# Bias columns first in their queue, the gate row in another bank, a token sum on GpSimd, a fifth unit bias on ScalarE

## The chip, the cores and the metric

The kernel runs on the 8 NeuronCores of one Trainium2 chip, one batch of 256 tokens on each; the cores exchange nothing. A time is the device time in microseconds (us) of the slowest core. The engines of a core are named as in the profile: PE (TensorE, matmuls, with PEld for its weight loads), DVE (VectorE), ACT (ScalarE), POOL (GpSimd) and SP (SyncE); SPq and ACTq are their queues for issuing transfers.

## The reference

Each batch x (256 tokens, 128 channels) goes through two modulated blocks.

```
mod = silu(c) @ wmod -> sa, ca, ga, sb, cb, gb          (six rows of 128)
ga, gb: sign kept, absolute value at least 0.25
h = layernorm(x) * (1 + ca) + sa
for 12 layers:                    # 16 heads of 8 channels, no softmax
    q, k, v = h @ Wqkv[i].T + bqkv[i];  att = q k^T * scale
    h = h + (att v) @ Wproj[i].T + bproj[i]
x = x + ga * h
h = layernorm(x) * (1 + cb) + sb
gates = top 2 of softmax(h @ Wg.T) over 8 experts, normalised
x = x + gb * sum_e gates_e * ((a_e * sigmoid(b_e)) @ Wo.T + bo),   a_e, b_e = halves of h @ W1[e].T + b1[e]
```

## The kernel before, in words

Since the attention has no softmax, a layer acts on the tokens linearly, and the kernel never forms the tokens of a layer. It carries two 128x128 matrices: t, the map from the normalised tokens w to the layer's input, and u, the product of w's Gram matrix with it. Both stand side by side in `tu`. Each layer forms k and gv from them, then the block product m = k^T gv, masked to the heads (`head_mask`), then s = m^T q and gs = m^T gq, and adds the layer's projection of s and gs to t and u in their PSUM banks. Per layer TensorE runs some 13 products of 128x128 in fixed order, VectorE evicts k, gv, t, u, m, q and gq, ScalarE evicts s, gs and the product of two weights that is made two layers ahead (`w_ahead`), and GpSimd builds bias tiles. Each engine's instructions are written out in order in one block per engine and wait on named semaphores; nothing is reordered by a scheduler. All matmuls are recorded on line 315, the transposes on 318.

Four places matter here.

*The opening.* SyncE issues x, then the weights of 12 layers and all other inputs (lines 160 to 205). ScalarE issues three small transfers (584 to 587): `c_mod_sb` (the condition c and two parts of wmod, 128.5 KB), `bkv_rows` (2 KB, once GpSimd has cleared that tile), and `bcol_sb`, the columns of the query and projection biases (12 KB in 128 pieces of 96 B). TensorE begins with eight products of ones by ones; then, in order, two modulation products (they need silu of c, hence c_mod), the bias rows product, one more product of ones, and for each half of the tokens a ones product (`ones_g_bank`) and a gram product (`gram_bank`), then the first layer's k and q from t. VectorE sums the projection bias columns into `beta` (line 742, needs bcol_sb), then makes `u0_shift` (746) and `u0_t` (750, shown as u_shift and u_t in the profile). TensorE's next products need u0_t. ScalarE makes bq_mean (608, from bcol_sb) and beta_mean (610) ahead of ones_g (612) and g_col (614).

*The gate row.* The row ga is the product of silu and a part of wmod. It is written to the bank of u (`ga_bank = u_bank`) behind layer 9, so TensorE first waits until VectorE has read the last u (`u_ready`). ScalarE copies it twice (665, 666), and VectorE turns it into gates in layer 10 (`gate_parts`, `attention_gains`).

*The lost bias.* Each layer ends with a product of 128x1 (bcol_sb, w_sb), after which the next layer's block product (gv, k) follows.

*The experts.* Seven experts by two token halves make 14 units of 512 columns in six PSUM slots; the eighth expert is computed turned. A unit is a bias written into its slot and three products (hidden_high, two; hidden_low, one). The bias comes from a TensorE product (`sel_r`, `b1_parts`), or, for units 7, 9, 11 and 13 (`BY_ACT`), from a ScalarE copy of a tile `b1_wide` (line 700), which waits until VectorE has read the unit six places before (`gm_ready`), and on which TensorE waits (`bias_written`). ScalarE takes the sigmoid of a unit (688), VectorE multiplies (gm, 939), GpSimd accumulates gm over experts (309). VectorE adds mean and centred tokens to `x1` (922) just before the router's steps (949 to 972), which end in `kept`, needed by every gm. x1 is read only by x1_bo (997), late.

Of the kernel before, what the change touches and what calls it, by code (L numbers as in the profile page):

```python
# [7 lines left out]
P = 128  # L8
# [15 lines left out]
def adaln_attention_moe(nc, x, c_mod, w_layer, b_kv, b_cols, wmod_rest, wg_t, w1_t, b1_sel, wo_t, bo_row, consts, out):  # L24
# [18 lines left out]
    BY_ACT = (7, 9, 11, 13)  # L43

    with ExitStack() as ctx:  # L45
# [14 lines left out]
        ga_bank, a_bank, mod2_bank, wt_bank = u_bank, k_bank, gq_bank[:, 2 * P:2 * P + 2], spare_bank  # L60
# [149 lines left out]
        def _(pool):  # L210
# [91 lines left out]

            for e in range(1, TURNED - 1):
                for t in range(NT):
                    pool.wait_ge(S["gm_ready"], e * NT + t + 1)
                    if e > 1:
                        pool.wait_ge(S["acc_step"], (e - 2) * NT + t + 1)
                    before = gm[:, 0, t] if e == 1 else acc[:, t]
                    nc.gpsimd.tensor_tensor(acc[:, t], before, gm[:, e, t], ALU.add).then_inc(S["acc_step"], 1)  # L309
# [3 lines left out]
        def _(pe):  # L313
# [68 lines left out]
            for layer in range(L):  # L382
# [5 lines left out]
                pe.wait_ge(S["gv_ready"], layer + 1)  # L388
                mm(m_bank[:, FIRST], k[:], gv[:]).then_inc(S["m_done"], 1)
# [37 lines left out]

                if layer + 2 <= LAST:
                    if layer == 0:
                        pe.wait_ge(S["ahead_ready"], 1)  # L430
                    else:
                        pe.wait_ge(S["bq_ready"], 2 * (layer + 1))
                    weights_ahead(layer + 2)
# [15 lines left out]
                if layer < LAST:  # L449
# [13 lines left out]
                    if layer == LAST - 2:  # L463

                        pe.wait_ge(S["u_ready"], LAST)
                        pe.wait_ge(S["wmod_in"], 16)
                        mm(ga_bank[:, FIRST], silu_bc[:], wmod_sb[:, 0, :]).then_inc(S["ga_row_mm"], 1)
# [115 lines left out]
        def _(act):  # L583
            act.dma_start(c_mod_sb[:], c_mod).then_inc(S["c_mod_in"], 16)
            act.wait_ge(S["rows_cleared"], 1)
            act.dma_start(bkv_rows[0:1, :], b_kv[0:2].rearrange("(o l) c -> o (l c)", o=1)).then_inc(S["bkv_rows_in"], 16)  # L586
            act.dma_start(bcol_sb[:], b_cols).then_inc(S["bcol_in"], 16)
# [18 lines left out]
                                 ACT.Copy).then_inc(S["bkv_first_ready"], 1)  # L606
            act.wait_ge(S["bcol_in"], 16)
# [3 lines left out]
            act.wait_ge(S["u0_shift_ready"], 1)  # L611
            nc.scalar.activation(ones_g[:], ones_g_bank[:, FIRST], ACT.Copy).then_inc(S["ones_g_ready"], 1)
            act.wait_ge(S["u0_ready"], 1)
            nc.scalar.activation(g_col[:], gram_bank[:, P:P + 1], ACT.Copy).then_inc(S["g_col_ready"], 1)  # L614
# [20 lines left out]
            for layer in range(L):  # L635
# [16 lines left out]
                if layer == 0:  # L652
                    copy_lost(1)
                if layer == 4:
# [8 lines left out]
                if layer == LAST - 2:  # L663
                    act.wait_ge(S["ga_row_mm"], 1)
                    nc.scalar.activation(raw_gates[:, FIRST], ga_bank[:, FIRST], ACT.Copy).then_inc(S["ga_copied"], 1)
                    nc.scalar.activation(gate_size[:, FIRST], ga_bank[:, FIRST], ACT.Abs).then_inc(S["ga_copied"], 1)
# [50 lines left out]
        def _(dve):  # L717
# [8 lines left out]
            for t in range(NT):  # L726
# [14 lines left out]
            dve.wait_ge(S["bcol_in"], 16)  # L741
            nc.vector.tensor_tensor_scan(beta[:], ones[:, 0:L], bcol_sb[:, 1, :], 0.0, ALU.mult,  # L742
                                         ALU.add).then_inc(S["beta_ready"], 1)
# [7 lines left out]
                                           op0=ALU.mult, op1=ALU.add).then_inc(S["u0_ready"], 1)  # L751

# [167 lines left out]
            dve.wait_ge(S["xc1_ready"], NT)  # L920
            for t in range(NT):
                nc.vector.tensor_scalar(x1[:, t, :], xc1[:, t, FIRST], xc1[:, t, MEAN_COL:WIDE], None,
                                        ALU.add).then_inc(S["x1_ready"], 1)
# [141 lines left out]
```

## Time and profile before

| | us |
|---|---|
| median of 3 runs | 75.3 (75.0, 75.3, 76.81) |
| the profiled execution | 74.95 |
| its span, on core 1 | 73.2 |
| spans of cores 0 to 7 | 71.9, 73.2, 72.2, 72.1, 71.4, 71.9, 71.9, 71.5 |
| busy on core 1: PE, PEld, DVE, ACT, POOL | 66.5, 60.4, 43.6, 35.1, 40.9 |
| chain that ended last, core 1 | PE 80%, DMA bcol_sb 10%, the rest 10% |
| issue of bcol_sb, of c_mod_sb on ACTq | 0.35, 0.43 |
| beta, bq_mean, beta_mean, each | 0.18 to 0.21 |
| a bias tile of 128x128 on GpSimd | 0.60, 0.76 the slower kind |
| wo_gain on GpSimd ends; first accumulation begins | 56.65; 60.52 |

A span counts from the first to the last instruction of one core; the device time is longer by what lies around it. Times within a trace are us from the start of the span, and a row gives start, duration, engine, line, instruction, output and inputs, shapes, and in brackets the idle time ahead of it and what ended that. A matmul on 32-bit data is recorded as two passes (x2), and the durations of neighbours overlap: what a product costs TensorE is the step from one start to the next. Busy PE is not PE at its peak.

### The profile page before, as it was taken

Reading aid. Unit: us, or ns where it says so; the run is one execution under the profiler, and the core shown is the slowest. Engines: PE = TensorE matmul, PEld = TensorE weight load, DVE = VectorE, ACT = ScalarE, POOL = GpSimd, SP = SyncE. Lnnn points to the kernel's source line nnn. Section 1 sums busy time; section 2 is a strip of 40 time slices with the busy share of each in tenths; the row PEclk is TensorE's granted clock in tenths of the full one; section 3 lists DMA queues with packets and bytes.
Section 4 is the critical chain, followed back from the end, with each engine's and each line's share of the span. In section 5 each row is a group of like instructions: output and inputs, shape, how many; then the busy total and the mean of one; then the engine's idle time right before and its main releaser. Section 6 shows DMA issues by size and latency. Waiting matters only on the chain.

```text
span 73.2 us, 1476 instructions; the slowest of 8 cores (71.4 to 73.2 us)
## 1 busy us (share of the span) xinstructions
PE 66.5 (91%) x458; PEld 60.4 (82%) x458; DVE 43.6 (60%) x167; ACT 35.1 (48%) x114; POOL 40.9 (56%) x72
## 2 busy tenths in 40 slices
PE   4999349999999999999999998989999999999960
PEld 4977249999999999999999998979857887889950
DVE  0063066154638255776868575864259999996660
ACT  0655040535442428396776864514422569667500
POOL 6227028006696663899999999000299009998000
PEclk9999995599999999999999999999999999999999
DMA  0987999999998999987500000000000000000002
GB/s 0 251 123 210 325 404 310 266 177 154 296 322 296 348 310 309 295 226 268 170 16 0 0 0 0 0 0 0 9 0 4 0 0 0 0 0 0 0 9 72
DMA packets 5114, 9.46 MB, mean 129 GB/s; under 512 B 1377, under 2 KB 2273, under 8 KB 4850
## 3 DMA queue, kind: packets, MB, share of 16 engines
q1 hardware_dynamic: 4672, 9.15, 43.5%
q10 hardware_dynamic: 434, 0.21, 1.0%
q8 instruction: 4, 0.07, 0.3%
q14 instruction: 4, 0.03, 0.1%
HBM read 9.23 MB, written 0.13 MB: 128 GB/s over the span
## 4 chain that ended last, share of the span: by engine, by line
PE 80%; DMA 10%; DVE 2%; issue 1%; POOL 1%; ACTq 1%; ACT 1%; DVEq 0%; POOLq 0%
PE bank L315 78%; DMA bcol_sb<-b_cols 10%; PE bank L318 1%; POOL bkv_rows L213 1%; ACT h_hi L683 1%; ACTq L586 1%; DVE u_t L750 0%; DVEq L45 0%; DVE u_shift L746 0%; DVE tu L777 0%; DVE gv L762 0%; DVE base L1010 0%; POOL ones L211 0%; DVE out_sb L1015 0%; DVE beta L742 0%
## 5 line engine op out<-in xcount | busy, mean ns | idle before, releaser
L252 POOL TENSOR_SCALAR gq_bias<-ones_g,bq_left 128x128 f32<-128x128 f32 x9 | 5.4, 600 | 8.7 <-ACT bq_left_mean L626 8.7
L755 DVE SCALAR_TENSOR_TENSOR k<-bkv_sb,bank 128x128 f32<-128x128 f32 x12 | 3.5, 288 | 10.9 <-PE bank L315 10.9
L248 POOL TENSOR_SCALAR gv_bias<-bkv_sb,g_col 128x128 f32<-128x128 f32 x11 | 6.6, 601 | 3.6 <-ACT g_col L614 3.6
L639 ACT ACTIVATE s<-bank 128x128 f32<-128x128 f32 x12 | 3.3, 277 | 10.9 <-PE bank L315 10.9
L255 POOL TENSOR_SCALAR u_bias<-ones_g,beta 128x128 f32<-128x128 f32 x10 | 7.6, 759 | 0.0
L315 PE MATMUL bank<-w_sb 128*128 128x256 f32 x22 | 7.2, 413 | 0.0
L315 PE MATMUL bank<-w_sb,tu 128*128 128x128 f32 x44 | 7.1, 282 | 0.0
L315 PEld LDWEIGHTS bank<-w_sb,tu 128*128 128x128 f32 x44 | 6.3, 199 | 0.3
L939 DVE SCALAR_TENSOR_TENSOR gm<-bank,kept,sig 128x256 f32<-128x256 f32 x14 | 6.2, 478 | 0.6 <-ACT sig L688 0.6
L315 PE MATMUL bank<-tu,w_sb 128*128 128x128 f32 x42 | 6.5, 275 | 0.0
L618 ACT ACTIVATE w_ahead<-bank 128x256 f32<-128x256 f32 x11 | 4.2, 383 | 4.4 <-PE bank L315 4.4
L688 ACT ACTIVATE sig<-bank 128x256 f32<-128x256 f32 x14 | 5.1, 380 | 2.1 <-PE bank L315 2.0
L315 PE MATMUL bank<-gv,k 128*128 128x128 f32 x24 | 5.6, 318 | 0.3 <-DVE gv L762 0.3
L315 PE MATMUL bank<-w_hi,h_hi 128*128 128x512 f32 x14 | 5.6, 402 | 0.2 <-ACT h_hi L683 0.2
L858 DVE TENSOR_TENSOR m<-bank,head_mask 128x128 f32<-128x128 f32 x12 | 3.5, 292 | 3.9 <-PE bank L315 3.9
L315 PE MATMUL bank<-w_hi,h_lo 128*128 128x512 f32 x14 | 5.6, 402 | 0.0
L309 POOL TENSOR_TENSOR acc<-acc,gm 128x256 f32<-128x256 f32 x8 | 5.6, 733 | 0.0
L315 PEld LDWEIGHTS bank<-tu,w_sb 128*128 128x128 f32 x42 | 5.6, 192 | 0.0
L315 PE MATMUL bank<-w_lo,h_hi 128*128 128x512 f32 x14 | 5.5, 394 | 0.0
L315 PEld LDWEIGHTS bank<-ones 128*128 128x128 f32 x20 | 4.1, 292 | 1.6 <-POOL ones L211 1.0
L315 PE MATMUL bank<-ones 128*128 128x128 f32 x20 | 4.3, 382 | 1.1 <-POOL ones L211 1.1
L282 POOL TENSOR_TENSOR w_lo<-w_sb,w_hi 128x512 fp32r<-128x512 f32 x4 | 5.1, 1268 | 0.0
(195 smaller groups left out, 185.8 us busy)
## 6 DMA issues: line engine op xcount, KB each, us to landing
w_sb<-w_layer SPq DMA_DIRECT2D x12, 320.0 KB, 9.5
w_sb<-w_t SPq DMA_DIRECT2D x2, 1024.0 KB, 17.5
bkv_sb<-b_kv SPq DMA_DIRECT2D x2, 512.0 KB, 10.9
b_wide<-b_sel SPq DMA_DIRECT2D x1, 1024.0 KB, 14.5
bkv_sb<-b_kv SPq DMA_DIRECT2D x1, 256.0 KB, 8.0
wmod_sb<-wmod_rest SPq DMA_DIRECT2D x1, 256.0 KB, 19.4
c_mod_sb<-c_mod ACTq DMA_DIRECT2D x1, 128.5 KB, 3.0
x_sb<-x SPq DMA_DIRECT2D x1, 128.0 KB, 3.2
```

Source lines behind the costliest of these rows:

```text
L248: nc.gpsimd.tensor_scalar(gv_bias[:, layer, :], bkv_sb[:, layer, SECOND], g_col[:], None, ALU.mult).then_inc(S["gv_bias_ready"], 1)
L252: nc.gpsimd.tensor_scalar(gq_bias[:, layer, :], ones_g[:], bq_left[:, layer:layer + 1], None, ALU.mult).then_inc(S["gq_bias_ready"], 1)
L255: nc.gpsimd.tensor_scalar(u_bias[:, layer, :], ones_g[:], beta[:, layer:layer + 1], None, ALU.mult).then_inc(S["u_bias_ready"], 1)
L282: nc.gpsimd.tensor_tensor(w1_lo[:, e, :], w1_sb[:, e, :], f32(w1_hi[:, e, :]), ALU.subtract).then_inc(S["low_by_pool"], 1)
L309: nc.gpsimd.tensor_tensor(acc[:, t], before, gm[:, e, t], ALU.add).then_inc(S["acc_step"], 1)
L315: return nc.tensor.matmul(dst, lhs_t, rhs, start=start, stop=stop, skip_group_check=True)
L618: nc.scalar.activation(w_ahead[:, layer % AHEAD, :], spare_bank[:, BOTH], ACT.Copy).then_inc(S["ahead_ready"], 1)
L639: nc.scalar.activation(s[:], s_bank[:, FIRST], ACT.Copy).then_inc(S["s_ready"], 1)
L688: nc.scalar.activation(sig[:, n % SLOTS, :], unit_slots[:, n % SLOTS, H:H1], ACT.Sigmoid).then_inc(S["sig_ready"], 1)
L755: nc.vector.scalar_tensor_tensor(out=k[:], in0=bkv_sb[:, layer, FIRST], scalar=1.0 / P, in1=k_bank[:, FIRST], op0=ALU.mult, op1=ALU.add).t ...
L858: nc.vector.tensor_tensor(m[:], m_bank[:, FIRST], head_mask[:], ALU.mult).then_inc(S["m_ready"], 1)
L939: nc.vector.scalar_tensor_tensor(out=gm[:, e, t, :], in0=unit_slots[:, n % SLOTS, 0:H], scalar=kept[:, t, e:e + 1], in1=sig[:, n % SLOTS, ...
```

## The change

Five edits. The transfer of bcol_sb is issued first on ScalarE's queue. VectorE's beta sum, and with it ScalarE's bq_mean and beta_mean, go behind u0_t and g_col. The gate row is written to the bank of the block product (`ga_bank = m_bank`), in layer 9 behind the product gs, and copied by ScalarE behind that layer's w_ahead copy; layer 10's block product now waits for these two copies. The x1 sum of the tokens goes from VectorE to GpSimd, ahead of its accumulations. Unit 6 gets its bias from a ScalarE copy.

```diff
-    BY_ACT = (7, 9, 11, 13)
+    BY_ACT = (6, 7, 9, 11, 13)
-        ga_bank, a_bank, mod2_bank, wt_bank = u_bank, k_bank, gq_bank[:, 2 * P:2 * P + 2], spare_bank
+        ga_bank, a_bank, mod2_bank, wt_bank = m_bank, k_bank, gq_bank[:, 2 * P:2 * P + 2], spare_bank
@@ gpsimd, behind wo_gain
+            pool.wait_ge(S["xc1_ready"], NT)
+            for t in range(NT):
+                nc.gpsimd.tensor_scalar(x1[:, t, :], xc1[:, t, FIRST], xc1[:, t, MEAN_COL:WIDE], None,
+                                        ALU.add).then_inc(S["x1_ready"], 1)
@@ tensor
                 pe.wait_ge(S["gv_ready"], layer + 1)
+                if layer == LAST - 1:
+                    pe.wait_ge(S["ga_copied"], 2)
                 mm(m_bank[:, FIRST], k[:], gv[:]).then_inc(S["m_done"], 1)
...
                     mm(gs_bank[:, FIRST], m[:], gq[:]).then_inc(S["gs_done"], 1)
 
+                if layer == LAST - 2:
+                    pe.wait_ge(S["wmod_in"], 16)
+                    mm(ga_bank[:, FIRST], silu_bc[:], wmod_sb[:, 0, :]).then_inc(S["ga_row_mm"], 1)
...
-                    if layer == LAST - 2:
-
-                        pe.wait_ge(S["u_ready"], LAST)
-                        pe.wait_ge(S["wmod_in"], 16)
-                        mm(ga_bank[:, FIRST], silu_bc[:], wmod_sb[:, 0, :]).then_inc(S["ga_row_mm"], 1)
@@ scalar
+            act.dma_start(bcol_sb[:], b_cols).then_inc(S["bcol_in"], 16)
             act.dma_start(c_mod_sb[:], c_mod).then_inc(S["c_mod_in"], 16)
             act.wait_ge(S["rows_cleared"], 1)
...
-            act.dma_start(bcol_sb[:], b_cols).then_inc(S["bcol_in"], 16)
...
+                if layer == LAST - 2:
+                    act.wait_ge(S["ga_row_mm"], 1)
+                    nc.scalar.activation(raw_gates[:, FIRST], ga_bank[:, FIRST], ACT.Copy).then_inc(S["ga_copied"], 1)
+                    nc.scalar.activation(gate_size[:, FIRST], ga_bank[:, FIRST], ACT.Abs).then_inc(S["ga_copied"], 1)
@@ vector
-            dve.wait_ge(S["bcol_in"], 16)
-            nc.vector.tensor_tensor_scan(beta[:], ones[:, 0:L], bcol_sb[:, 1, :], 0.0, ALU.mult,
-                                         ALU.add).then_inc(S["beta_ready"], 1)
             dve.wait_ge(S["shift_ready"], 1)
...
                                            op0=ALU.mult, op1=ALU.add).then_inc(S["u0_ready"], 1)
+
+            dve.wait_ge(S["bcol_in"], 16)
+            nc.vector.tensor_tensor_scan(beta[:], ones[:, 0:L], bcol_sb[:, 1, :], 0.0, ALU.mult,
+                                         ALU.add).then_inc(S["beta_ready"], 1)
...
-            dve.wait_ge(S["xc1_ready"], NT)
-            for t in range(NT):
-                nc.vector.tensor_scalar(x1[:, t, :], xc1[:, t, FIRST], xc1[:, t, MEAN_COL:WIDE], None,
-                                        ALU.add).then_inc(S["x1_ready"], 1)
```

ScalarE's order at the start of the program, before (a row is line, instruction, output and inputs, shape):

```order
L584 DMA c_mod_sb<-c_mod 128x257
L586 DMA bkv_rows<-b_kv 1x512
L587 DMA bcol_sb<-b_cols 128x24
...
L605 ACTIVATE bkv_sb<-bank 128x512
L608 ACTIVATE bq_mean<-bcol_sb 128x12
L610 ACTIVATE beta_mean<-beta 128x12
L612 ACTIVATE ones_g<-bank 128x128
L614 ACTIVATE g_col<-bank 128x1
```

and of the change:

```order
L589 DMA bcol_sb<-b_cols 128x24
L590 DMA c_mod_sb<-c_mod 128x257
L592 DMA bkv_rows<-b_kv 1x512
...
L610 ACTIVATE bkv_sb<-bank 128x512
L613 ACTIVATE ones_g<-bank 128x128
L615 ACTIVATE g_col<-bank 128x1
L617 ACTIVATE bq_mean<-bcol_sb 128x12
L619 ACTIVATE beta_mean<-beta 128x12
```

The column transfer has passed the two others, and the two means have gone behind the copies of the ones product and the gram column.

TensorE's order from layer 9's gs product to layer 10's block product, before (gq,m is gs; wmod_sb,silu_bc the gate row; gv,k the block product):

```order
L315 MATMUL bank<-gq,m 128x128
L315 MATMUL bank<-w_sb 128x256
L315 MATMUL bank<-w_ahead,s 128x128
L315 MATMUL bank<-w_ahead,gs 128x128
L315 MATMUL bank<-s,w_sb 128x128
L315 MATMUL bank<-gs,w_sb 128x128
L315 MATMUL bank<-bcol_sb,w_sb 128x1
L315 MATMUL bank<-wmod_sb,silu_bc 128x128
L315 MATMUL bank<-gv,k 128x128
```

and of the change:

```order
L320 MATMUL bank<-gq,m 128x128
L320 MATMUL bank<-wmod_sb,silu_bc 128x128
L320 MATMUL bank<-w_sb 128x256
L320 MATMUL bank<-w_ahead,s 128x128
L320 MATMUL bank<-w_ahead,gs 128x128
L320 MATMUL bank<-s,w_sb 128x128
L320 MATMUL bank<-gs,w_sb 128x128
L320 MATMUL bank<-bcol_sb,w_sb 128x1
L320 MATMUL bank<-gv,k 128x128
```

The gate product has gone from the end of layer 9 to the place behind gs, six products earlier.

## Rows read from the trace of the kernel before

**Rows 1.** the cores view: span and mean granted TensorE clock.

```profile
core 1: 73.2 us, clock 0.977
core 2: 72.2 us, clock 1.000
```

**Rows 2.** the chain of waits, core 1: start us, duration us, what.

```profile
2.01 7.33 DMA bcol_sb<-b_cols
...
10.24 34.42 PE bank L315 x266
```

**Rows 3.** the chain of waits of core 2.

```profile
2.04 7.46 DMA bcol_sb<-b_cols
...
9.77 0.36 DVE u_shift L746
...
10.56 33.01 PE bank L315 x266
```

**Rows 4.** core 1 in time order: start, duration, instruction, idle before and releaser.

```profile
3.98 0.20 ACT L593 ACTIVATE sig_c<-c_mod_sb 128x1 f32<-128x1 f32 x1
...
5.14 1.10 PE L315 MATMUL bank<-bkv_rows,ones 128*128 128x512 f32 x2
...
7.09 0.39 PE L315 MATMUL bank<-w 128*128 128x129 f32 x2
...
9.83 0.35 DVE L750 SCALAR_TENSOR_TENSOR u_t<-bank,one_ca,u_shift 128x128 f32<-128x128 f32 x1
...
10.24 0.49 PE L315 MATMUL bank<-w_sb,u_t 128*128 128x128 f32 x2 [2.32 <-DVE u_t L750]
```

**Rows 5.** core 2 in order of time, the same stretch.

```profile
4.39 0.20 ACT L593 ACTIVATE sig_c<-c_mod_sb 128x1 f32<-128x1 f32 x1 [0.47 <-DMA c_mod_sb<-c_mod]
...
5.08 1.01 PE L315 MATMUL bank<-silu_bc,c_mod_sb 128*128 128x1 f32 x4 [0.24 <-ACT silu_bc L595]
...
5.96 2.05 PE L315 MATMUL bank<-bkv_rows,ones 128*128 128x512 f32 x2
...
9.50 0.39 PE L315 MATMUL bank<-w 128*128 128x129 f32 x2
```

**Rows 6.** core 1, stretch 12 to 14: busy times, then clock, DMA share, GB/s.

```profile
12.00:14.00 2.00, 2.00 (x9) 1.82 (x9) 0.81 (x3) 0.56 (x2) 0.51 (x1) 0.50 1.02 278
```

**Rows 7.** DMA issues: count, KB, us from issue to landing.

```profile
c_mod_sb<-c_mod ACTq DMA_DIRECT2D x1, 128.5 KB, 3.0
```

**Rows 8.** core 1 in order of time: a regular layer, then the end of layer 9.

```profile
22.33 0.28 PE L315 MATMUL bank<-bcol_sb,w_sb 128*128 128x1 f32 x2
...
22.52 0.46 PE L315 MATMUL bank<-gv,k 128*128 128x128 f32 x2
...
43.79 0.38 ACT L618 ACTIVATE w_ahead<-bank 128x256 f32<-128x256 f32 x1 [0.16 <-PE bank L315]
...
44.48 0.28 PE L315 MATMUL bank<-bcol_sb,w_sb 128*128 128x1 f32 x2
...
45.03 0.49 PE L315 MATMUL bank<-wmod_sb,silu_bc 128*128 128x128 f32 x2 [0.27 <-DVE tu L777]
...
45.36 0.39 PE L315 MATMUL bank<-gv,k 128*128 128x128 f32 x2
```

**Rows 9.** core 1 in order of time, the experts' stage.

```profile
56.26 0.67 DVE L922 TENSOR_SCALAR x<-xc 128x128 f32<-128x128 f32 x2
...
59.17 2.44 DVE L939 SCALAR_TENSOR_TENSOR gm<-bank,kept,sig 128x256 f32<-128x256 f32 x6
...
59.95 0.40 PE L315 MATMUL bank<-b_parts,sel_r 128*128 128x512 f32 x1
...
60.14 0.60 ACT L700 ACTIVATE bank<-b_wide 128x512 f32<-128x512 f32 x1 [0.31 <-DVE gm L939]
...
60.79 0.19 PEld L315 LDWEIGHTS bank<-w_hi,h_hi 128*128 128x128 f32 x1 [0.19 <-ACT bank L700]
...
62.08 0.60 DVE L981 SCALAR_TENSOR_TENSOR denom<-total,two 128x2 f32<-128x2 f32 x1
```

More of the change, by code:

```diff
@@ L606, in _ @@
                                  ACT.Copy).then_inc(S["bkv_first_ready"], 1)
+            act.wait_ge(S["u0_shift_ready"], 1)
+            nc.scalar.activation(ones_g[:], ones_g_bank[:, FIRST], ACT.Copy).then_inc(S["ones_g_ready"], 1)
+            act.wait_ge(S["u0_ready"], 1)
+            nc.scalar.activation(g_col[:], gram_bank[:, P:P + 1], ACT.Copy).then_inc(S["g_col_ready"], 1)
             act.wait_ge(S["bcol_in"], 16)
@@ L610, in _ @@
             nc.scalar.activation(beta_mean[:], beta[:], ACT.Copy, scale=1.0 / P).then_inc(S["beta_mean_ready"], 1)
[L611 to L614, printed above, removed]
             def copy_ahead(layer):
@@ L662, in _ @@
                     round_weights(2 * (layer - 5) + 1)
[L663 to L666, printed above, removed]
             act.wait_ge(S["a_done"], 1)
```

## The prediction

> **What bounds the kernel now.** I read the cores first, then the chain of waits, then the opening in order of time. The profiled execution took 74.95 us. Its slowest core is core 1 with a span of 73.2, so 1.75 lies around the span. Core 2 ends at 72.2 [rows 1], core 3 at 72.1, and the other five at 71.4 to 71.9. What the slowest core loses against the next one, 1.0, is therefore all that a gain on core 1 alone can bring.
>
> The chain of core 1 [rows 2] runs through the landing of bcol_sb, 7.33 us after its issue at 2.01, and from 10.24 on it is TensorE in one piece of 34.42. Core 2 [rows 3] has the same landing in its chain, but its piece of 266 matmuls takes 33.01. The difference, 1.41, is clock. On core 1 TensorE sat idle for 2.32 us before the first product of u_t at 10.24 [rows 4], and afterwards its granted clock was 0.50, the 1.2 GHz level, over 12 to 14 us [rows 6].
>
> The cores are of two kinds in the opening, and this decides the forecast. On core 1 the product for the bias rows took 1.10 [rows 4], on core 2 it took 2.05 [rows 5]: there TensorE ran these matmuls at half the pace until about 9.4, though the clock column shows 1.000 for the core [rows 1]; only the durations tell. So on core 1 the last product of the gram bank begins at 7.09 and TensorE then has only the two products of t_t before it idles; on core 2 the last gram product begins at 9.50, when bcol_sb has all but landed. Cores 4 to 7 are of core 1's kind without its later clock loss (their pieces of 266 take 33.0), cores 0 and 3 of core 2's kind. **The wait that the change removes is worth about two us on five cores and almost nothing on three**, and these three are the slowest once core 1 is out of the way.
>
> **The change, part by part.** *Basis sum behind u_t.* On core 1 the gram product at 7.09 with its 0.39 is over at 7.48. u_shift, which needs the ones product one step earlier, takes 0.36 [rows 3] and would be done at about 7.65, u_t takes 0.35 [rows 4], and the product of u_t could start at 8.1 instead of 10.24: minus 2.1. With the 2.32 of idle time gone I also take back the 1.41 of clock, since the cores with a shorter idle time lost none. On core 2 u_t waits for u_shift, which begins at 9.77 behind beta [rows 3]; the ones product, one step of 0.2 to 0.4 before the gram product at 9.50 [rows 5], allows about 9.7, so the gain is 0.07. The beta sum (0.2) now stands between u_t and k on VectorE, and bq_mean and beta_mean (0.2 each) behind g_col on ScalarE; all three fall into the time in which VectorE waits for the product of gv, over 0.3, and q is needed later still. I cost them at nothing; without that cover it would be 0.2.
>
> *Bias columns first in their queue.* ScalarE issues bcol_sb, then c_mod, so c_mod leaves later by the 0.35 to 0.43 that one such issue takes. It landed 3.0 after its issue [rows 7], and the sigmoid began at 3.98 on core 1 [rows 4], where ScalarE itself was ready at 3.9, and at 4.39 on core 2 after a wait of 0.47 for it [rows 5]. silu, the modulation products and everything that TensorE has queued behind them (bias rows, ones, gram) move by this much: 0.25 on cores of the first kind, 0.4 on the second. The bounds: nothing, if x and c_mod together were what filled the transfer engines, and 4.3, if c_mod took the 7.33 that bcol_sb took. I take 0.4, since c_mod is still issued ahead of the first weights (about 1.2 against 1.29), as it was, while bcol_sb was issued behind three of them. On core 2 the shift falls into its half-speed stretch, and what slides behind the end of that stretch runs at double pace, so about half of it is left: plus 0.2. The Trainium skill, page "DMA: Bandwidth & Descriptors", section "Queues, rings and completion order", says that a transfer engine goes round its queues and leaves one only between packets of several descriptors; by that rule c_mod would wait for x at most and the 0.4 stands.
>
> *Gate row.* In the regular layers the block product follows the lost-bias product after 0.19 (22.33 to 22.52). Between layers 9 and 10 it takes 0.88 (44.48 to 45.36), because the gate product waits 0.27 for tu and then runs [rows 8]: 0.69 more. In the new place the product still costs its 0.22 to 0.23 of TensorE, so the gain is 0.47. What it adds is a wait of the layer-10 block product for two ScalarE copies. They now follow the w_ahead copy (43.79 [rows 8], 0.22 later through the inserted product): 44.29 and 44.46, done at 44.73, while the product is due at 44.67 + 0.22 = 44.89. Behind that wait stand all products of layer 10; it would cost 0.3 if the copies came 0.45 later. The bounds are 0.1 and 0.69, and I take 0.47. The other stall of that place, at 48.0, comes from layer 10 having nothing to fill TensorE with, and stays.
>
> *Fifth unit bias on ScalarE.* The bias product at 59.95 goes, and TensorE could start unit 6 there: 0.23, the step from one such product to the next [rows 9]. ScalarE gets a copy like that at 60.14, 0.60 long, and it must wait for the first gm, 59.17 plus some 0.45. *Token sum on GpSimd.* This takes 0.67 (56.26) off VectorE ahead of the router [rows 9]; the logits come at about 56.3, so up to 0.5 of it reaches the first gm. On GpSimd it costs some 1.2 (0.60 each, as for the bias tiles) between wo_gain, done at 56.65, and the first accumulation at about 60; it is hidden, and its reader is the late x1_bo. With the first gm done at 59.15 the copy ends at 59.75, before the 59.95 at which TensorE wants it. The copy for unit 7 then ends at 60.65 to 60.7, and TensorE, 0.23 earlier, wants it at 60.64; today it waits there too, 0.19 on the weight load [rows 9]. So of the 0.23 I keep 0.1. If only 0.2 of the 0.5 arrives, the copies end at 60.05 and 61.0, and the part costs 0.15. Bounds: plus 0.2, minus 0.23. A row for such a collision exists: denom, on 128x2 numbers, took 0.60 while GpSimd accumulated [rows 9]. The Trainium skill, page "SBUF — State Buffer", section "Who interferes with whom", says that a VectorE instruction with two SBUF inputs waits for a GpSimd instruction that reads SBUF; by it the router's order sum could wait for the second token sum, about 0.3, and the part would be nothing or a small loss. The trace agrees in denom's row.
>
> The end of the kernel has no other gain: GpSimd's accumulations end about 0.2 before TensorE asks for them, and the last VectorE steps are as before.
>
> **The sum.** Core 1: 73.2 - 2.1 + 0.25 - 1.41 - 0.47 - 0.1 = 69.4. Core 2: 72.2 - 0.07 + 0.2 - 0.47 - 0.1 = 71.7. The slowest core decides: 71.7 + 1.75 = 73.45, I say 73.5. That is 1.45 (1.9%) under the profiled execution and 1.8 (2.4%) under the median of the runs, 75.3, which lies 0.35 above the profiled one. About 2% (1.5 us) is what a measurement of this kernel can tell from no change, so the forecast lies close to that line.
>
> **The rivals.** (1) *A core at half pace falls to 1.2 GHz again*, as core 1 did; the new gap before the modulation products, some 0.4 longer, would be its occasion. Price 1.41 on 73.45: 74.9. For it speaks that core 1 did so; against it that the 2.32 gap is gone and the new one is short. 0.12.
>
> (2) *Transfer of c_mod late: slower.* It now goes with the crowd of weights as bcol_sb did. At 7.33 it would land at 8.5, the modulation products would start at 9.2 instead of 5.08, TensorE would idle over four us from 4.8, and core 2 would end 4.1 later: 72.2 + 4.1 - 0.6 + 1.75 = 77.5. It decides from the point at which core 2's net shift passes 1.6 (1.0 of distance to core 1 and 0.6 of gains), that is from c_mod 1.6 to 3.2 late. Against it: it is still issued ahead of all weights, and issued at 0.81 it took 3.0 [rows 7]. 0.05 for the whole price, and 0.1 for a delay of about 1 us, which gives 74.2.
>
> (3) *Experts' stage gives back*: the ScalarE copies become what TensorE waits for, by the collision above. Plus 0.25 on the sum: 73.7. 0.15.
>
> (4) *No core at half pace.* Then the sum for core 1 holds for all: 69.4 to 69.7 + 1.75, about 71.3. Three of eight cores were of the slow kind, and all of them would have to escape: 0.05.
>
> (5) *The change does not do what it says*: the wait for the columns goes but another landing takes its place (weights 0 and 1, bias rows). The first layer's products of t_t ran at 7.3 on core 1 without a wait, so weights 0 were there; with one us of it on every core the sum is 73.45 + 1.0 = 74.5. 0.05.
>
> The forecast proper keeps 0.48. Its own range is 73.0 to 74.0. The range to hold 8 in 10 runs from 72.6 (the gate row at 0.69, the bias at 0.23 and no shift from c_mod give 72.9, and case 4 lies below) to 75.0 (case 1 and the mild form of case 2). Faster by over 2% are times under 73.8: 0.42 of the forecast's 0.48, half of case 3 and case 4, together 0.55. Within 2%: 0.40. Slower by over 2%: 0.05.
>
> **What the next profile would show.** Right: no idle time of TensorE before the product of u_t on any core; no bcol_sb in a chain; all cores' clocks at 1.0; the spread between cores wider than now, with those of the half-pace opening last; the block product of layer 10 0.19 after the lost-bias product; unit 6 starting where its bias product stood. Wrong: a sigmoid of c_mod later than 4.8; a clock under 1.0 on the slowest core; TensorE waiting for L700's copies by more than 0.2; or a slowest core of core 1's kind, which would mean that the half-pace opening is not what bounds.

## The result, and the profile of the changed kernel

The changed kernel takes 78.26 us, the median of 4 runs (77.72 to 78.8), the kernel before 75.59 beside it. The ratio is 1.040, 95% interval 1.028 to 1.053: slower. The forecast was 73.5, with a range of 72.6 to 75.0. The profiled execution took 78.47; its slowest core is core 0 with a span of 76.7, so 1.77 lies around the span. Medians, and ranges in brackets behind them, count every execution; the ratios compare only executions in which neither die ran at a lower clock than the other and which lie within 1.5% of the fastest of their kernel. Compared so on the chip of the first experiments, the kernel before took 73.9 and the changed one, run again, 77.1 and 77.6: there the loss is 3.4.

The cores view of the changed kernel, to be read against [rows 1]:

```profile
core 0: 76.7 us, clock 0.956
core 1: 73.8 us, clock 1.000
...
core 4: 73.4 us, clock 0.977
...
core 7: 76.1 us, clock 0.955
```

All eight cores are slower than core 2 was before (72.2), and the spread has grown to 3.3. The chain of waits of core 0 (start us, duration us, what):

```profile
1.27 8.29 DMA c_mod_sb<-c_mod
...
9.57 0.21 ACT sig_c L598
...
10.26 4.55 PE bank L320 x14
...
14.91 0.36 DVE u_shift L748
...
15.30 0.36 DVE u_t L752
...
15.70 35.90 PE bank L320 x290
```

In [rows 3] the transfer of the columns stood in this chain; now it is the transfer of c_mod. Behind it come the modulation products, then without a pause u_shift, u_t and the long piece of matmuls. The DMA issues of the changed kernel (count, KB, us from issue to landing), the first of them against [rows 7]:

```profile
c_mod_sb<-c_mod ACTq DMA_DIRECT2D x1, 128.5 KB, 8.3
...
bcol_sb<-b_cols ACTq DMA_DIRECT2D x1, 12.0 KB, 3.5
```

The columns land 3.5 after their issue instead of 7.3, c_mod 8.3 instead of 3.0: the two have changed places. The opening of core 0 in order of time:

```profile
0.81 0.42 ACTq L589 DMA_DIRECT2D bcol_sb<-b_cols  x1
...
1.27 0.48 ACTq L590 DMA_DIRECT2D c_mod_sb<-c_mod  x1
1.27 1.41 SPq L172 DMA_DIRECT2D w_sb<-w_layer  x3
...
9.57 0.20 ACT L598 ACTIVATE sig_c<-c_mod_sb 128x1 f32<-128x1 f32 x1 [5.72 <-DMA c_mod_sb<-c_mod]
...
10.26 1.01 PE L320 MATMUL bank<-silu_bc,c_mod_sb 128*128 128x1 f32 x4 [5.61 <-ACT silu_bc L600]
...
11.13 2.05 PE L320 MATMUL bank<-bkv_rows,ones 128*128 128x512 f32 x2
...
15.56 0.17 DVE L756 TENSOR_TENSOR_SCAN beta<-ones,bcol_sb 128x12 f32<-128x12 f32 x1
...
15.70 0.49 PE L320 MATMUL bank<-w_sb,u_t 128*128 128x128 f32 x2 [0.23 <-DVE u_t L752]
```

Against core 2 before [rows 5] the sigmoid is 5.18 later (9.57 against 4.39), the modulation products 5.18 (10.26 against 5.08), and the first product of u_t 5.14 (15.70 against 10.56). The idle time of 2.32 before that product [rows 4] is down to 0.23, and one of 5.61 stands before the modulation products. Over all cores the sigmoid now starts at 6.40 (core 1) to 9.57 (core 0), before at 3.98 to 4.39, and the slowest two cores are the two with the latest sigmoid (9.57 and 8.68).

Only a little of the lateness is made up: 5.14 later at the first product of u_t, less 0.40 in the layers and 0.10 among the experts, is 4.64, and core 0 has 4.59 more than core 2 had (76.75 against 72.15, which the cores view rounds).

Three stretches, read off the timelines of each kernel on a core at full clock, serve all that follows. They run from the first product of u_t to the last block product (gv, k of layer 11), from there to the first hidden product of the experts, and from there to the first out_sb copy:

```
                        layers   between   experts
before                  36.76    6.61      15.57
changed                 36.36    6.61      15.46
gate row alone          36.36    6.60      15.58
fifth bias alone        36.76    6.61      15.97
token sum alone         36.76    6.60      15.55
basis sum behind alone  36.76    6.60      15.57
```

### The profile page after: what moved, and what is told of

Its sections match the earlier page's. It is cut to its first block, busy times and chain, and to the rows that moved or that the text cites. A ratio compares the mean times of both kernels' runs of the same rounds, so it can differ in the third digit from the quotient of the medians.

```text
span 76.7 us, 1475 instructions; the slowest of 8 cores (73.4 to 76.7 us)
## 1 busy us (share of the span) xinstructions
PE 66.8 (87%) x457; PEld 60.3 (79%) x457; DVE 42.4 (55%) x165; ACT 35.2 (46%) x115; POOL 42.0 (55%) x74
## 4 chain that ended last, share of the span: by engine, by line
PE 80%; DMA 11%; DVE 2%; ACT 1%; issue 1%; ACTq 1%; DVEq 0%
PE bank L320 79%; DMA c_mod_sb<-c_mod 11%; PE bank L323 1%; ACT h_hi L688 1%; ACTq L589 1%; ACT silu_bc L600 1%; DVE u_t L752 0%; DVE u_shift L748 0%; DVEq L45 0%; DVE gv L768 0%; DVE base L1012 0%; ACT sig_c L598 0%; DVE out_sb L1017 0%; DVEq L747 0%; ACTq L685 0%
## 5 line engine op out<-in xcount | busy, mean ns | idle before, releaser
L320 PE MATMUL bank<-w_sb 128*128 128x256 f32 x22 | 6.6, 381 | 0.0
L320 PE MATMUL bank<-silu_bc,c_mod_sb 128*128 128x1 f32 x4 | 1.0, 357 | 5.6 <-ACT silu_bc L600 5.6
L320 PEld LDWEIGHTS bank<-silu_bc,c_mod_sb 128*128 128x128 f32 x4 | 0.9, 322 | 5.8 <-ACT silu_bc L600 5.8
## 6 DMA issues: line engine op xcount, KB each, us to landing
c_mod_sb<-c_mod ACTq DMA_DIRECT2D x1, 128.5 KB, 8.3
```

Of the source, the lines that this page charges most:

```text
L320: return nc.tensor.matmul(dst, lhs_t, rhs, start=start, stop=stop, skip_group_check=True)
```

## The experiments

Two theories stand against each other in most of them. Theory A: c_mod is late because it now begins to move when the weights do, and shares the transfer engines with them. Theory A2: it is late because the 128 small pieces of the columns stand ahead of it in its own queue. In the expectations A1 is theory A with the later issue alone, and theory C says that the other four edits cost part of the time. All kernels are told by their difference to the changed kernel or to the one before. All runs down to the one without the product of ones are from one chip, those of each other edit alone from another.

**The column transfer alone, on the kernel before.**

```diff
+            act.dma_start(bcol_sb[:], b_cols).then_inc(S["bcol_in"], 16)
             act.dma_start(c_mod_sb[:], c_mod).then_inc(S["c_mod_in"], 16)
             act.wait_ge(S["rows_cleared"], 1)
...
-            act.dma_start(bcol_sb[:], b_cols).then_inc(S["bcol_in"], 16)
```

> The kernel before with the bias columns issued first and nothing else. Theory A: the opening as in the changed kernel, the sigmoid of c_mod at 6.4 to 9.6, no gain behind it: 0.5 to 0.6 slower than the changed kernel, 78.5 to 79.2. Theory C: clearly below the changed kernel, under 77.5.

Measured: 78.24 (77.79 to 78.39), ratio 1.058 (1.053 to 1.064). Its slowest core in order of time:

```profile
8.15 0.20 ACT L593 ACTIVATE sig_c<-c_mod_sb 128x1 f32<-128x1 f32 x1 [4.25 <-DMA c_mod_sb<-c_mod]
```

This one line, moved, costs the whole loss, and more: 4.3 over before (73.9), and 0.8 over the changed kernel run again on this chip (77.47, below), which has the gains of the other edits. The time is just under the 78.5 to 79.2 expected, and above the 77.5 under which theory C put it. The stretches stay at 36.75, 6.61 and 15.58.

**The other four edits without it**: the changed kernel with the order c_mod, rows, columns, as before.

```diff
-            act.dma_start(bcol_sb[:], b_cols).then_inc(S["bcol_in"], 16)
             act.dma_start(c_mod_sb[:], c_mod).then_inc(S["c_mod_in"], 16)
...
+            act.dma_start(bcol_sb[:], b_cols).then_inc(S["bcol_in"], 16)
```

> The changed kernel with ScalarE's three transfers in their old order (c_mod, bias rows, bias columns); the other four edits stay. Theory A (the moved transfer alone costs the time, because it pushes c_mod among the weights): c_mod's sigmoid starts at 4.0 to 4.4 again, from the first product of u_t to the end each core keeps the gain of 0.55 to 0.6 against before, and the time is 0.5 to 1.5 under before, 73.7 to 75.0. Theory C (the other edits cost part of it, by the later beta sum or the GpSimd sum): over 75.6, and the interval from the product of u_t to the end is no shorter than before.

Measured: 73.57 (73.20 to 76.85), ratio 0.994 (0.991 to 0.996). That is just under the 73.7 to 75.0 of theory A; theory C, over 75.6, is out. The sigmoid is back at 3.98 to 4.12 on seven cores and at 5.15 on one. The slowest core, 0 with 71.4, opens at half pace: its first product of u_t is at 10.38. On a quick core the same product comes at 8.28, but there the columns are now missed at their next reader (core 3 in order of time):

```profile
8.28 0.49 PE L320 MATMUL bank<-w_sb,u_t 128*128 128x128 f32 x2 [0.23 <-DVE u_t L752]
...
10.05 0.18 DVE L756 TENSOR_TENSOR_SCAN beta<-ones,bcol_sb 128x12 f32<-128x12 f32 x1 [1.83 <-DMA bcol_sb<-b_cols]
```

Its layers take 37.89 instead of 36.36, so most of the 2.1 is given back there; on core 6 they take 37.34, and cores 4 and 7, at 69.5, give nothing back.

**One piece ahead of c_mod instead of 128**: a throw-away transfer of 96 bytes is issued first, then c_mod, rows, columns. c_mod leaves as late as in the change, with nothing to speak of ahead of it.

```diff
-            act.dma_start(bcol_sb[:], b_cols).then_inc(S["bcol_in"], 16)
+            act.dma_start(scratch[:], b_cols[0:1]).then_inc(S["scratch_in"], 16)
             act.dma_start(c_mod_sb[:], c_mod).then_inc(S["c_mod_in"], 16)
...
+            act.dma_start(bcol_sb[:], b_cols).then_inc(S["bcol_in"], 16)
```

> The changed kernel with a throw-away transfer of one piece of 96 bytes issued first instead of the columns, then c_mod, bias rows, columns. c_mod is issued as late as in the changed kernel, about 1.27, but with no 128 small pieces ahead of it. Theory A1 (the later issue alone puts c_mod among the weights): the sigmoid of c_mod at 6 to 9, time 77.5 to 78.8. Theory A2 (c_mod waits for the 128 pieces ahead of it in its own queue): the sigmoid at 4.2 to 4.8, time 73.5 to 75.2.

Measured: 76.83 (76.71 to 77.03), ratio 1.040 (1.037 to 1.043). On the slowest core:

```profile
1.36 0.37 ACTq L591 DMA_DIRECT2D c_mod_sb<-c_mod  x1
...
7.30 0.20 ACT L600 ACTIVATE sig_c<-c_mod_sb 128x1 f32<-128x1 f32 x1 [3.30 <-DMA c_mod_sb<-c_mod]
```

The sigmoid is at 5.25 to 7.31 over the cores, and the time lies between the two ranges expected, 73.5 to 75.2 and 77.5 to 78.8: neither theory alone is the whole. Against the four edits alone (73.57) the later issue costs 3.3 by itself. The changed kernel, run again on this chip, adds some 0.6. So the place of the issue makes most of the loss, the 128 pieces the smaller part.

**The changed kernel again**, with no edit, to have it beside the others.

> The changed kernel, on the same chip as the next three, for comparison. If the column transfer ahead of c_mod is the whole loss, the time is near 78, 4 to 5 over the changed kernel with its old order of transfers; c_mod's sigmoid at 6 to 9.6.

Measured: 77.47 (77.12 to 78.81), the sigmoid at 5.89 to 8.11. This is 3.9 over the kernel with the old order of transfers (73.57), at the edge of the 4 to 5 expected.

**The weights held back**: the change, with the 128 small pieces still ahead of c_mod, but SyncE issues its first weights only once c_mod has landed.

```diff
             sp.dma_start(x_sb[:], x.rearrange("(t p) c -> p t c", p=P)).then_inc(S["x_in"], 16)
+            sp.wait_ge(S["c_mod_in"], 16)
             load_layer(0)
```

> The changed kernel, but SyncE issues the first weights only when c_mod has landed; the columns stay first. Theory A (c_mod is late because the first weights run beside it): with them out of the way it lands at about 4.0, sigmoid at 4.1 to 4.6 although 128 small pieces are ahead of it; the weights come 2.5 to 3 later, which the opening can take on slow-opening cores: 73.4 to 75.0. Theory A2 (its place behind the small pieces of its own queue): sigmoid still after 5.5, and with weights late too 79 or more.

Measured: 74.29 (74.03 to 74.94), ratio 1.007 (1.002 to 1.011). Its slowest core in order of time, and the row of c_mod among its DMA issues:

```profile
4.99 1.29 SPq L172 DMA_DIRECT2D w_sb<-w_layer  x3
4.99 0.20 ACT L599 ACTIVATE sig_c<-c_mod_sb 128x1 f32<-128x1 f32 x1 [1.07 <-DMA c_mod_sb<-c_mod]
```

```profile
c_mod_sb<-c_mod ACTq DMA_DIRECT2D x1, 128.5 KB, 3.7
```

c_mod lands 3.7 after its issue on this core, 2.7 after it on the quickest, and the sigmoid is at 4.02 to 4.99, for 3.98 to 4.39 before. With the small pieces ahead and no weights beside it c_mod is nearly on time: theory A holds, and A2 can be at most the small rest. The kernel gains nothing over before, since the first weights leave 2.7 to 3.7 later, by core, and are waited for in the first layers (their stretch is 37.8 to 37.9 on four cores).

The records of single pieces tell the same. c_mod moves in 128 pieces; given are the starts of its first and last, and how many KB of weights and other tensors had been started on SyncE's queue before each:

```
                              first   KB by then   last   KB by then
before, core 1                2.03       0         3.33       75
before, core 2                2.10       0         3.85      242
changed, core 0               3.22      50         8.96    1,058
changed, core 1               2.83      55         5.78      392
one piece ahead, core 0       3.17      35         6.73      577
one piece ahead, core 1       2.40       0         4.72      350
weights held back, core 5     2.49       0         4.58        0
```

The median piece itself took 47 ns in every one of these kernels. No piece became slower; the pieces wait between those of the weights. To start first is not enough: with one piece ahead, c_mod's first piece came 0.16 to 0.39 ahead of the weights' first on four cores (core 1: 2.40 against 2.75), and 350 to 415 KB of weights still started before its last one.

**Columns second**: c_mod, columns, rows.

```diff
-            act.dma_start(bcol_sb[:], b_cols).then_inc(S["bcol_in"], 16)
             act.dma_start(c_mod_sb[:], c_mod).then_inc(S["c_mod_in"], 16)
+            act.dma_start(bcol_sb[:], b_cols).then_inc(S["bcol_in"], 16)
```

> The changed kernel with c_mod issued first, the columns second, the bias rows third. Theory A: c_mod as before (sigmoid 4.0 to 4.4); the columns, issued at about 1.27, now run among the first weights themselves and land at 6 to 8.5, as c_mod does in the changed kernel; needed at 8.3 or later: 73.2 to 73.8. It would be over 74.5 only if the bias rows, now third, came after 6.5 and TensorE waited for them.

Measured: 74.57 (73.58 to 75.77), ratio 1.002 (0.995 to 1.009). The sigmoid is on time (3.95 to 5.02), but now the next transfer in the queue is late, and the time is over the 73.2 to 73.8 expected, by the exception that was named with it. The columns landed 4.7 to 6.1 after their issue. The slowest core of the profiled execution (75.71):

```profile
7.61 2.08 PE L320 MATMUL bank<-bkv_rows,ones 128*128 128x512 f32 x2 [1.90 <-DMA bkv_rows<-b_kv]
```

**Columns inside c_mod's transfer**: 24 columns more in c_mod_sb, and no transfer of their own.

```diff
-        c_mod_sb = sb("c_mod_sb", [P, 1 + 2 * P])
+        c_mod_sb = sb("c_mod_sb", [P, 1 + 2 * P + 2 * L])
...
-            act.dma_start(bcol_sb[:], b_cols).then_inc(S["bcol_in"], 16)
```

> The changed kernel with the bias columns carried inside c_mod's transfer as 24 more columns (1124 instead of 1028 bytes a piece), one issue at 0.81 and no own transfer for them. Theory A: the sigmoid at 4.0 to 4.5 and no wait for the columns; the forecast's sum without its shift of c_mod, 73.0 to 73.6, and if the half-pace opening of some cores bounds, core spans spread from 69.3 to 71.7. Rival: the wait for the columns was hidden by the half-pace opening on the slowest cores, and the time equals that of the old transfer order within 0.5.

Measured: 73.38 (73.25 to 73.40), ratio 0.993 (0.990 to 0.996). Core 1 (71.6) and then core 3 (69.6) in order of time:

```profile
5.66 2.06 PE L320 MATMUL bank<-bkv_rows,ones 128*128 128x512 f32 x2
...
10.50 0.50 PE L320 MATMUL bank<-w_sb,u_t 128*128 128x128 f32 x2
```

```profile
5.34 1.40 PE L320 MATMUL bank<-bkv_rows,ones 128*128 128x512 f32 x2
...
8.53 0.49 PE L320 MATMUL bank<-w_sb,u_t 128*128 128x128 f32 x2 [0.23 <-DVE u_t L751]
```

Now nobody waits for the columns. Five cores have spans of 69.3 to 70.0 and three, which open at half pace, of 71.5 or 71.6. These three set the time, and on them the columns had not been waited for. So the rival of the expectation holds as well: the time is within 0.2 of that of the old order (73.57), and what the merged transfer frees are cores that do not decide.

**The same without one product of ones** (the filler between the bias rows product and the ones products).

```diff
-WARM_UP, UNTIL_W, UNTIL_A = 8, 1, 1
+WARM_UP, UNTIL_W, UNTIL_A = 8, 0, 1
```

> The kernel with the columns inside c_mod's transfer, and without the one filler product of ones between the bias rows and the first half of the tokens. If the half-pace opening bounds (TensorE without a gap from the modulation products to the product of u_t on the slowest cores), these cores gain the filler's 0.43: slowest span 71.1 to 71.3, time 72.9 to 73.1. Rival: the filler keeps the clock up, and without it more cores open at half pace or one falls: same or up to 1.4 slower.

Measured: 72.93 (72.85 to 73.31), ratio 0.989 (0.984 to 0.994). This is the fastest version on record, 1.1% under the kernel before and about 6% under the changed one. It gains 0.45 on the version above. One product less in a half-pace stretch would be of that size, and the traces show it at that place: the half-pace cores start the product of u_t at 9.83 to 10.14, and one at 10.52, where they did at 10.40 to 10.50. More cores opened at half pace, six of eight for three, but none lost clock later.

**Each other edit alone, on the kernel before.** The diffs are the parts of the change's diff.

Basis sum behind u_t:

> The kernel before with only the beta sum and the two means behind u_t; the columns stay last in their queue. Theory: c_mod is where it was (sigmoid at 4.0 to 4.4). On cores whose opening runs at full pace the first product of u_t begins at 8.2 to 8.6 in place of 10.2, but the columns are then waited for later (bias of q), so these cores gain 0 to 2; cores whose opening is at half pace gain at most 0.1 and decide the time: ratio 0.99 to 1.00. Rival: the wait for the columns ahead of u_t was what cost the time, and the kernel gains 1 to 2 us on the slowest core (ratio 0.975 to 0.985).

Measured: 73.92 (73.70 to 77.62), ratio 1.000 (0.996 to 1.005). Cores 0, 2, 5 and 6 start the product of u_t at 8.17 to 8.62 and their layers take 36.96 to 37.62; the four others, at half pace, start it at 10.21 to 10.42 and decide. The span is 71.9.

Gate row:

> The kernel before with only the gate row in the block product's bank, behind gs of layer 9. Theory of the prediction: the step from the first product of u_t to layer 10's block product loses the 0.47 that the product and its wait for tu took beyond their 0.22, so on cores at full clock the stretch from that first product to the last gv product of layer 11 falls from 36.76 to 36.25 to 36.36, layer 10's block product comes 0.19 behind the lost-bias product, and the time is 0.4 to 0.5 lower (0.6%). Rival: the block product of layer 10 now waits for the two ScalarE copies; then the stretch stays above 36.5 and the wait shows on that product. Rival of no effect: what is saved is waited for at the next stall of layer 10 (48.0 in the profile before), and the stretch stays 36.76.

Measured: 73.78 (73.20 to 75.92), ratio 0.995 (0.988 to 1.002). The times alone do not show the gain; the traces do: layers 36.35 to 36.37 on all eight cores, 0.40 less than before.

Token sum:

> The kernel before with only the token sum on GpSimd. The first gm comes 0.5 earlier behind the first hidden product (3.63 for 4.14), as in the full change. Theory: nothing that TensorE waits for hangs on it while the bias of unit 6 comes from TensorE, apart from the 0.19 at unit 7, so first hidden product to first out_sb copy is 15.4 to 15.57. Rival: VectorE is what the experts' stage hangs on, and an earlier first gm brings the end forward by 0.3 to 0.5. Rival the other way: GpSimd is later with its accumulations by the 1.2 of the two sums and the end is 0.1 to 0.5 later.

Measured: 74.68 (73.80 to 77.53), ratio 1.002 (1.000 to 1.005). The first gm comes 3.63 behind the first hidden product for 4.15 before, and the experts' stretch is 15.54 to 15.58: nothing.

Fifth bias:

> The kernel before with only the fifth bias on ScalarE. The token sum stays on VectorE, so the first gm comes where it was, 4.14 after the first hidden product. Prediction's working for an expert stage without the earlier gm: TensorE wants unit 6 at its old bias product's place (59.95 there) while the copy, which needs the first gm, ends 0.8 later; the stretch from the first hidden product to the first out_sb copy rises from 15.57 to 15.7 to 15.85. Rival: the wait takes the place of one that came anyway at unit 7 (0.19 on its weight load), and the stretch is 15.4 to 15.6.

Measured: 74.86 (73.99 to 76.17), ratio 1.004 (0.998 to 1.009). The experts' stretch is 15.96 to 15.98 on all eight cores, 0.40 longer, more than the 0.13 to 0.28 expected. Core 0 in order of time, its first hidden product at 52.99:

```profile
57.15 2.05 DVE L939 SCALAR_TENSOR_TENSOR gm<-bank,kept,sig 128x256 f32<-128x256 f32 x5
...
57.72 0.60 ACT L700 ACTIVATE bank<-b_wide 128x512 f32<-128x512 f32 x1 [0.62 <-DVE gm L939]
...
58.38 0.19 PEld L315 LDWEIGHTS bank<-w_hi,h_hi 128*128 128x128 f32 x1 [0.73 <-ACT bank L700]
```

The copy waits for the first gm, and TensorE 0.73 for the copy. The edit is a loss alone and a gain only with the token sum: 0.40 and -0.02 apart, -0.12 together (the mean of the eight cores is 15.57 before and 15.45 with both). The ratio leaves open whether the time moved.

## Why the forecast was wrong, step by step

**The step that failed is the shift of c_mod.** The forecast took 0.4 for it, between bounds of 0 and 4.3, and what was measured lies beyond the far bound: on core 0 the sigmoid was 5.18 later than on core 2 before. It is later than 4.8, the forecast's first sign of being wrong, on all eight cores. The far bound came from the right row, the 7.33 of bcol_sb [rows 2]; the value was taken near the other end by an argument. That argument was that c_mod is still issued ahead of the first weights, "about 1.2 against 1.29". The profile after shows both issues at 1.27, and the margin on which it leaned, under 0.1, was less than the 0.46 by which the issue moved. Before, c_mod's pieces began at 2.03 to 2.49, and what moved beside them was mostly x: the weights stood behind x in SyncE's queue and began at 2.81 to 3.13. The last piece of c_mod and the last of x started within 0.08 of each other on every core (3.23 to 3.85 and 3.31 to 3.93). In the changed kernel x moves beside the small pieces only, its last piece starts at 2.64 to 2.93, the weights begin at 2.37 to 2.77, and c_mod's first piece comes at 2.83 to 3.34, behind them.

What c_mod's transfer costs thus hangs on what the other queue holds while it moves, not on how long an issue lasts. The Trainium skill, page "DMA: Bandwidth & Descriptors", section "Queues, rings and completion order", has the engines go round their queues packet by packet. The trace agrees in that c_mod's pieces are strewn among 1,058 KB of the other queue. The forecast had read it as a wait for x at most; but going round means that c_mod shares with whatever the other queue holds, and once x was through it held weights.

**The mechanism was rival 2**, which stood at 0.05 in full and 0.1 in a mild form. It priced a landing at 8.5, products at 9.2 and 77.5 in all; measured were 9.5, 10.26 and 78.5, one us more at each. It was thought to decide from c_mod 1.6 to 3.2 late: the smallest delay among the cores (2.4, core 1) gave a span of 73.8, over the 73.2 of before, and the largest 76.7.

**The clock, rival 1.** Core 0 lost nothing to the clock in its layers (they take 36.36). But its granted clock fell in the opening, while TensorE sat idle from 4.65 to 10.26. The stretches of core 0 (busy times of five engines, then granted clock, DMA share, GB/s):

```profile
8.00:10.00 2.00, 0.00 (x0) 0.00 (x0) 0.00 (x0) 0.40 (x2) 0.00 (x0) 0.50 1.00 275
...
12.00:14.00 2.00, 2.00 (x7) 1.35 (x6) 0.00 (x0) 0.60 (x1) 0.00 (x0) 0.50 0.98 275
```

A granted clock of 0.50, the 1.2 GHz level, stands over 12 to 14 in place of [rows 6]. The bias rows product takes 2.05 or 2.06 on seven of the eight cores, and 1.59 on core 4, where before it took 2.05 on core 2 and 1.10 on core 1. So in this execution nearly all cores opened at half pace. For core 0 that was no further loss against core 2, but hardly a core was left that could be quick. That the change does it is not shown: with the columns second, where c_mod was on time, seven cores opened at half pace too. On core 1 the granted clock reads 1.00 all the same (its bias rows product, then its stretch):

```profile
7.97 2.06 PE L320 MATMUL bank<-bkv_rows,ones 128*128 128x512 f32 x2
```

```profile
8.00:10.00 2.00, 2.00 (x4) 0.97 (x5) 0.41 (x2) 0.61 (x3) 0.00 (x0) 1.00 1.05 208
```

**Basis sum: right.** Forecast for a quick core were 8.1 plus the shift; the basis sum alone gives 8.17 to 8.62, and a half-pace core 10.21 to 10.42. The beta sum at 15.56 costs nothing in the changed kernel. The cover for it was the early landing of the columns, though: where they are last, beta waits 1.83, which the forecast had not priced because it took the edits together.

**Gate row: right in place, 0.07 too much in sum.** Core 0 of the changed kernel in order of time, against [rows 8]:

```profile
47.21 0.39 PE L320 MATMUL bank<-wmod_sb,silu_bc 128*128 128x128 f32 x2
...
48.35 0.27 ACT L661 ACTIVATE raw_gates<-bank 128x128 f32<-128x128 f32 x1
48.50 0.28 ACT L662 ACTIVATE gate_size<-bank 128x128 f32<-128x128 f32 x1
...
48.76 0.28 PE L320 MATMUL bank<-bcol_sb,w_sb 128*128 128x1 f32 x2
...
48.93 0.46 PE L320 MATMUL bank<-gv,k 128*128 128x128 f32 x2
```

The block product follows the lost-bias product after 0.17. The copies end at 48.78, 0.15 ahead of it; the forecast had 44.73 against 44.89, the same margin. From block product to block product this step shrinks from 3.83 to 3.36, the 0.47 of the forecast, and the next one grows from 3.05 to 3.13, which leaves 0.40.

**Fifth bias and token sum: right, 0.12 for 0.1.** Core 0 of the changed kernel, against [rows 9]:

```profile
58.67 0.47 PE L320 MATMUL bank<-w_hi,h_hi 128*128 128x512 f32 x1 [0.25 <-ACT h_hi L688]
...
60.28 1.20 POOL L305 TENSOR_SCALAR x<-xc 128x128 f32<-128x128 f32 x2
...
61.18 0.17 DVE L963 TENSOR_TENSOR order<-over,equal 128x16 f32<-128x16 f32 x1
...
62.30 2.05 DVE L941 SCALAR_TENSOR_TENSOR gm<-bank,kept,sig 128x256 f32<-128x256 f32 x5
...
62.88 0.60 ACT L705 ACTIVATE bank<-b_wide 128x512 f32<-128x512 f32 x1
...
63.53 0.19 PEld L320 LDWEIGHTS bank<-w_hi,h_hi 128*128 128x128 f32 x1 [0.20 <-ACT bank L705]
63.61 0.43 PE L320 MATMUL bank<-w_hi,h_hi 128*128 128x512 f32 x1
...
64.33 0.19 PEld L320 LDWEIGHTS bank<-w_hi,h_hi 128*128 128x128 f32 x1 [0.26 <-ACT bank L705]
...
65.04 5.61 POOL L314 TENSOR_TENSOR acc<-acc,gm 128x256 f32<-128x256 f32 x8
...
65.55 0.25 DVE L983 SCALAR_TENSOR_TENSOR denom<-total,two 128x2 f32<-128x2 f32 x1
```

The first gm comes 3.63 behind the first hidden product, for 4.15 in [rows 9] (59.17, with its first hidden product at 55.02): all of the 0.5 arrives. Unit 6 starts 4.94 behind it, where its bias product had stood at 4.93. TensorE waits 0.20 and 0.26 for the two copies, which is why only a tenth of a us is left of the product saved; 0.26 is over the 0.2 that the forecast named as a sign of being wrong. The collision of rival 3 did not come: while GpSimd made the two sums (60.28 to 61.48), VectorE's order sum beside them took 0.17 at 61.18, as 0.18 before. By the rule that the forecast took from the Trainium skill, page "SBUF — State Buffer", section "Who interferes with whom", it could have waited 0.3; here it did not, on any of the eight cores. For denom [rows 9], which reads two tiles of SBUF, the trace bears the rule out in both kernels: it ended within 0.03 of the end of the GpSimd accumulation beside it (62.68 against 62.66 on core 1 before, 65.80 against 65.79 on core 0 after), and so took 0.60 before and 0.25 after.

**Which cores decide: right.** With the columns in c_mod's transfer the quick cores have spans of 69.3 to 70.0 and the half-pace cores 71.5 and 71.6, where the forecast had 69.4 and 71.7; the time is 73.38 for its 73.5. With c_mod first, in this order or the old one (73.57), the sum stands to within 0.2.

**What it would have been worth is shown in part.** The forecast set 73.5 against 75.3, a gain of 2.4%. In the executions of before that the ratios use, the slowest core is mostly a half-pace core of 71.9 or so, and the time 73.6 to 74.7, 73.9 in the middle. Against these the repaired change gains 0.6 to 0.7%, which is the 0.40 and the 0.12 of the gate row and the experts. Most of the rest of the forecast's gain was the 1.0 by which core 1 was slowest in the profile shown. Such a core, with a mean granted clock of 0.977 or less, stands in 26 of the 58 executions of before on the two chips, in 4 of 10 of the four other edits with the old order of transfers, in 1 of 11 of the basis sum alone, and in none of 8 with the merged transfer (four with, four without the ones product). Over all executions the merged transfer is 2.1% under before (73.38 against 74.95). Whether the wait that is gone is what kept that clock down, as the forecast's 1.41 has it, no experiment settles, and eight executions are few.

**What stays open**: why a core opens at full or at half pace. Three of eight cores did the latter in the profile of before, four with the basis sum alone, three with the merged transfer, seven in the changed kernel, six without the ones product. The changed kernel run again had all eight at half pace. Open, too, is why the order sum did not wait for GpSimd where denom did.

## What to carry to other kernels

A small transfer at the start that everything waits for was late here when the weights of the other queue moved beside it, and nearly on time when they started well behind it (0.57 to 0.88 before) or were held back. Before another transfer is put ahead of it, read when its first and last pieces move and what the bulk queue moves in that time, not the order of the issues. If both are early needs, put the small one's bytes into the other's transfer; here that cost nothing to be seen (2.9 to 3.6 from issue to landing, by core, as before) and served both, as the Trainium skill, page "DMA: Bandwidth & Descriptors", section "Rules for kernel authors", advises for small transfers. A bound that comes from a row of the same kernel weighs more than an argument over a margin of 0.1 us, above all where it would turn the sign.

## What the runs showed of the hardware

- A transfer of 128.5 KB in 128 pieces landed 2.9 to 3.6 us after its issue, by core, when it was issued at 0.81, 5.1 to 8.3 after it when it was issued at 1.27, together with the first weights, and 2.7 to 3.7 after it when it was issued at 1.27 or 1.28 and the weights were held back; the median piece took 47 ns in all three.
- The granted clock of a stretch does not always tell the pace. On core 1 of the changed kernel it reads 1.00 over 8 to 10 while the bias rows product takes 2.06, as on core 0 under 0.50; only the duration shows it.
- A VectorE instruction on 128x2 numbers, denom, ended within 0.03 us of the end of the GpSimd accumulation beside it, before and after, and took 0.60 and 0.25; the order sum, on 128x16, took 0.17 in the middle of a GpSimd sum of 0.60.
- Two edits of one stage did not add: the fifth bias cost 0.40 alone, the token sum gave 0.02, and both gave 0.12.
